# A graph network's edge loop on one core: node one-hots in one instruction, further blocks in a pass of their own, TensorE unrolled by two groups

### Which function is being tuned?

```python
def _L1_gnn_ref(x, edge_index, edge_attr, W1, b1, W2, b2, W_ih, b_ih, W_hh, b_hh):
    src, dst = edge_index[0], edge_index[1]
    m = jnp.concatenate([x[src], x[dst], edge_attr], axis=-1)
    m = jax.nn.relu(m @ W1.T + b1) @ W2.T + b2
    aggr = jnp.zeros_like(x).at[dst].add(m)
    # then a GRU cell of aggr and x
x = _layernorm(x + _L0_gnn_ref(x, edge_index, edge_weight, L0_gnn_W, L0_gnn_b), axis=-1)
x = _layernorm(x + _L1_gnn_ref(x, edge_index, edge_weight1, ...), axis=-1)
```

### What was edited?

`node_hot` (128x5x64) is made by one comparison of the lane numbers with `dst_rel`, that is `dst` minus its group's base, which one subtraction makes for all edges before the loop. A reduction over the five tiles gives `hot_sum` (128x64), and the row of counts is one product with it, not five. The dummy product `ps_mark` that reported the end of the gathers is gone; the last gather reports it. The branches and what they enclose are gone from the loop: `further_blocks`, a block of instructions behind it, goes over all groups again for them, if there is one at all. SyncE and TensorE have loop bodies of two groups, no longer four; the rows that SyncE loads have two buffers, not four. VectorE keeps four groups to a body, and loads four numbers for them, not twelve; TensorE loads none, SyncE two per body. GpSimd's and ScalarE's parts of the loop are as they were.

```diff
-        dst_rows = sb("m_dst_rows", [C, S, GE], I32)
-        attr_rows = sb("attr_rows", [9, S, GE], BF16)
-        b_rows = sb("b_rows", [C, S + 1, 3 * HD], BF16)
+        dst_rows = sb("m_dst_rows", [C, 2, GE], I32)
+        attr_rows = sb("attr_rows", [9, 2, GE], BF16)
+        b_rows = sb("b_rows", [C, 2, 3 * HD], BF16)
...
+        def sum_at_nodes(pe, h):
+            pe.matmul(ps_sum[0:1, h, C:2 * C], ones[:, 0:1], hot_sum[:, h, :], start=True, stop=True)
+            for j in range(G):
+                last = pe.matmul(ps_sum[:, h, 0:C], hidden[:, h, j, :], node_hot[:, h, j, :], start=(j == 0), stop=(j == G - 1))
+            return last
+        def make_node_hot(dve, h, rel):
+            return dve.tensor_tensor(node_hot[:, h, :, :], lane_row[:, 0:C].unsqueeze(1).to_broadcast([P, G, C]),
+                                     rel.unsqueeze(2).to_broadcast([P, G, C]), ALU.is_equal)
+        def make_hot_sum(dve, h):
+            return dve.tensor_reduce(hot_sum[:, h, :], node_hot[:, h, :, :].rearrange("p j c -> p c j"), AX_X, ALU.add)
...
         def _(sp):
...
-                wait(sp, gathered, g - (S - 1))
...
-                extra_blocks(sp, here, extra)
-            over_groups(sp, NG, body, lambda g0, n: load_blocks(sp, rel_tab, regs, g0, n))
+                wait(sp, gathered, g - 1)
...
+            over_groups(sp, NG, body, lambda g0, n: load_bases(sp, rel_tab, regs, g0, n), slots=2)
...
         def _(dve):
...
-                for j in range(G):
-                    last = dve.tensor_scalar(node_hot[:, slot, j, :], lane_row[:, 0:C], start, cols(dst_f, g * G + j, 1),
-                                             ALU.add, ALU.is_equal)
-                last.then_inc(made, 1)
...
+            def nodes_of(g, h):
+                make_node_hot(dve, h, cols(dst_rel, g * G, G)).then_inc(node_made, 1)
+                dve.wait_ge(node_made, g + 1)
+                make_hot_sum(dve, h).then_inc(node_hot_made, 1)
...
+            rel = dst_rel.rearrange("p (a b) -> p a b", b=G)
+            dve.tensor_tensor(rel, rel, base_col[:, :].unsqueeze(2).to_broadcast([P, NG, G]), ALU.subtract).then_inc(cleared, 1)
...
-                extra_blocks(dve, blocks[s + 2], extra)
                 if not is_first(g):
-                    make_node_hot(g - 1, 1 - h, cols(base_col, g - 1, 1), node_hot_made)
-                    add_pre(*last_of(g, s, use))
+                    nodes_of(g - 1, 1 - h)
+                    pre(*last_of(g, s, use))
                     if not (isinstance(g, int) and g < 2):
-                        keep_first(g - 2, h, blocks[s])
-                    sum_extras(g - 1, blocks[s + 1])
-            over_groups(dve, NG, body, lambda g0, n: load_blocks(dve, rel_tab, regs, g0, n))
+                        keep(g - 2, h, bases[s])
...
         def _(pe):
...
-                    for j in range(G):
-                        pe.matmul(ps_sum[0:1, slot, C:2 * C], ones[:, 0:1], node_hot[:, slot, j, :], start=(j == 0), stop=(j == G - 1))
...
-                extra_blocks(pe, blocks[s + 2], extra)
-                pe.matmul(ps_mark[:, 0:1], ones_bf[:, :], ones_bf[:, 0:1], start=True, stop=True).then_inc(gathered, 1)
...
+                gather_b(pe, h, h).then_inc(gathered, 1)
                 if not is_first(g):
-                    sum_blocks(g - 1, 1 - h, blocks[s + 1])
-            over_groups(pe, NG, body, lambda g0, n: load_blocks(pe, rel_tab, regs, g0, n))
+                    sum_group(g - 1, 1 - h)
+            over_groups(pe, NG, body, slots=2)
...
+def over_extra_blocks(eng, rel_tab, regs, body):
+    eng.load(regs[0:1], rel_tab[0:1, 0, NG + 1:NG + 2])
+    last = eng.snap(regs[0]).with_bounds(min_val=0, max_val=(1 << 30) - 1)
+    total = eng.snap(eng.snap(last & 0x1FFFF) + (last >> 17))
+    with eng.If(total > 0):
+        with eng.Fori(0, NG) as g:
...
```

More of the change, by code:

```diff
@@ L190, in program @@
         counts_row = tables[0:1, 0:2 * NB_ROWS].bitcast(F32)
[L191 removed]
+        messages(nc, dst, attr9, lane_row, base_col, base_lane, block_col, ones, src_flat, src_hi, src_lo, weight, dst_f, c_parts, rel_tab, sums, counts_row, tables[:, 2 * NB_ROWS:], a_dram, b_dram)
         update(nc, eps, x1_dram, x1T_dram, sums, counts_row, tables, src_flat, edge_cols[:, :, :].rearrange("p a b -> p (a b)"), W2_T, b2_row, Wih_x, Whh_x, out)
@@ L1122, in _, with load_bases, messages @@
             sp.wait_ge(stored[1], 64 * (NU // 2))
[L1125 to L1150, removed]
+def load_bases(eng, rel_tab, regs, g0, count):
+    eng.load(regs[0:count], rel_tab[0:1, 1, bass.ds(g0 + 2, count)])
+    return [eng.snap(r).with_bounds(min_val=0, max_val=N - 1) for r in regs[0:count]]
+def over_extra_blocks(eng, rel_tab, regs, body):
[4 more added lines that the diff above has]
+        with eng.Fori(0, NG) as g:
+            eng.load(regs[1:2], rel_tab[0:1, 0, bass.ds(g + 2, 1)])
+            eng.load(regs[2:3], rel_tab[0:1, 1, bass.ds(g + 2, 1)])
+            v = eng.snap(regs[1]).with_bounds(min_val=0, max_val=(1 << 30) - 1)
+            base = eng.snap(regs[2]).with_bounds(min_val=0, max_val=N - 1)
+            x0 = eng.snap(v & 0x1FFFF)
+            x1 = eng.snap(x0 + (v >> 17))
+            with eng.Fori(x0, x1) as x:
+                k = (x - x0 + 1).with_bounds(min_val=1, max_val=KB - 1)
+                body(g, x, k, (base + k * C).with_bounds(min_val=0, max_val=N - 1))
+def messages(nc, dst, attr9, lane_row, base_col, base_lane, block_col, ones, src_flat, src_hi, src_lo, src_f, dst_rel, c_parts, rel_tab, sums, counts_row, spare, a_dram, b_dram):
     with ExitStack() as ctx:
@@ L1168, in messages @@
+        dst_hot = spare[0:C, 2 * S * G * HD + 4 * G * C:2 * S * G * HD + 4 * G * C + 2 * GE].rearrange("p (a b) -> p a b", a=2)
         hidden = src_flat[:, 0:4 * G * HD].bitcast(F32).rearrange("p (a b c) -> p a b c", a=2, b=G)
         ps_pre = ctx.enter_context(nc.psum_tensor("ps_pre", [P, 2, 1024], F32))
-        ps_sum = ctx.enter_context(nc.psum_tensor("ps_msum", [P, 3, 512], F32))
-        ps_mark = ctx.enter_context(nc.psum_tensor("ps_mark", [P, 512], F32))
-        rows_in = [sem(f"edge_rows_in{s}") for s in range(S)]
+        ps_sum = ctx.enter_context(nc.psum_tensor("ps_msum", [P, 2, 512], F32))
@@ new lines, in attribute_terms, with gather_b @@
+        def attribute_terms(pe, slot, h):
+            for j in range(G):
+                pe.matmul(ps_pre[:, h, j * HD:(j + 1) * HD], attr_rows[:, slot, j * P:(j + 1) * P], c_parts[:, :],
+                          start=j in (0, 4), stop=False, skip_group_check=True)
+        def gather_b(pe, slot, h):
+            for j in range(G):
+                for i in range(3):
+                    last = pe.matmul(ps_pre[:, h, j * HD:(j + 1) * HD], dst_hot[:, h, j * P:(j + 1) * P],
+                                     b_rows[:, slot, i * HD:(i + 1) * HD], start=False, stop=False, skip_group_check=True)
+            return last
@@ new lines, in make_hot_sum, with add_pre, add_sums @@
+        def make_hot_sum(dve, h):
+            return dve.tensor_reduce(hot_sum[:, h, :], node_hot[:, h, :, :].rearrange("p j c -> p c j"), AX_X, ALU.add)
+        def add_pre(dve, s, h):
+            return dve.tensor_tensor(hidden[:, h, :, :], split3(ps_pre[:, h, 0:G * HD], G), a_rows[:, s, :, :], ALU.add)
+        def add_sums(dve, h, start):
+            here = cols(sums, start, C)
+            there = counts_row[:, bass.ds(start, C)]
+            dve.tensor_tensor(there, there, ps_sum[0:1, h, C:2 * C], ALU.add)
+            return dve.tensor_tensor(here, here, ps_sum[:, h, 0:C], ALU.add)
@@ new lines, in relu @@
+        def relu(act, h):
+            return act.activation(hidden[:, h, :, :], hidden[:, h, :, :], ACT.Relu)
+        every_group(nc, dst, attr9, base_lane, base_col, dst_rel, b_dram, a_dram, rel_tab, dst_rows, attr_rows, b_rows, dst_hot, src_i, a_rows, sums, counts_row, src_f, src_hi, src_lo,
+                    attribute_terms, gather_b, sum_at_nodes, make_node_hot, make_hot_sum, add_pre, add_sums, relu)
+        further_blocks(nc, dst, attr9, base_lane, block_col, dst_rel, b_dram, a_dram, rel_tab, dst_rows, attr_rows, b_rows, dst_hot, hot_at, rel_at, src_i, a_rows, src_f,
+                       attribute_terms, gather_b, sum_at_nodes, make_node_hot, make_hot_sum, add_pre, add_sums, relu)
@@ L1173, in messages, with every_group, sem @@
+def every_group(nc, dst, attr9, base_lane, base_col, dst_rel, b_dram, a_dram, rel_tab, dst_rows, attr_rows, b_rows, dst_hot, src_i, a_rows, sums, counts_row, src_f, src_hi, src_lo,
+                attribute_terms, gather_b, sum_at_nodes, make_node_hot, make_hot_sum, add_pre, add_sums, relu):
+    with ExitStack() as ctx:
+        def sem(name):
+            return ctx.enter_context(nc.semaphore(name))
+        rows_in = [sem(f"edge_rows_in{s}") for s in range(2)]
         a_in = [sem(f"a_rows_in{s}") for s in range(S)]
@@ L1185, in _, with body @@
         def _(sp):
-            regs = [sp.alloc_register(f"msg_sp{i}") for i in range(2 * (S + 2))]
```

(168 more changed lines are left out.)

28 lines of the change are left out of this document (10 added, 18 removed).

### What did one profiled run look like?

One profiled execution on the slowest core, in us unless ns is written; L12 is line 12 of the kernel. 1 busy time (PEld: TensorE's weight loads), 2 busy tenths in 40 slices (PEclk: granted clock), 3 DMA queues, 4 the chain that ended last, 5 costly groups with the idle time before them and its releaser, 6 DMA issues. The chain is left out here.

```text
span 11339.4 us, 231284 instructions
## 1 busy us (share of the span) xinstructions
PE 8316.1 (73%) x62880; PEld 6382.4 (56%) x62881; DVE 5922.5 (52%) x18169; ACT 2173.3 (19%) x7321; POOL 7690.3 (68%) x7653
## 2 busy tenths in 40 slices
PE   4777755655555665566566665999999999999999
PEld 3666633333333333333355554888888888888885
DVE  6999953333333333333399985444444444444443
ACT  0000011111111111111277751111111111111111
POOL 3666657777777777777755541777777777777771
PEclk9999965556555555655555555555555555555555
DMA  6500022222222222222244432333333333333331
GB/s 247 233 0 0 0 61 77 77 77 75 75 74 76 76 74 75 75 75 75 69 111 111 111 95 79 90 86 86 86 87 86 86 86 86 87 86 86 86 82 34
DMA packets 614478, 946.79 MB, mean 83 GB/s; under 512 B 191566, under 2 KB 368073, under 8 KB 614189
## 3 DMA queue, kind: packets, MB, share of 16 engines
q1 hardware_dynamic: 414442, 637.16, 19.3%
q0 software_dynamic: 200000, 309.20, 9.8%
HBM read 688.50 MB, written 257.25 MB: 83 GB/s over the span
## 5 line engine op out<-in xcount | busy, mean ns | idle before, releaser
L1209 POOL DMA_INDIRECT tables<-a_half,src_i x3125 | 3049.4, 976 | 1270.8 <-issue 948.2
L811 POOL DMA_INDIRECT moved<-tables,place x3125 | 3149.7, 1008 | 1020.9 <-issue 949.9
L780 PE MATMUL ps_place<-place_hot,ones_bf 128*128 128x392 bf16 (+3 forms) x4996 | 1169.5, 383 | 1557.4 <-DVE place_hot L743 1557.3
L780 PEld LDWEIGHTS ps_place<-place_hot,ones_bf 128*128 128x128 bf16 x4996 | 553.7, 130 | 2223.6 <-DVE place_hot L743 1915.5
L1330 PE MATMUL ps_msum<-tables,src_cols 128*128 128x64 f32 x6250 | 1497.9, 427 | 0.0
L1330 PEld LDWEIGHTS ps_msum<-tables,src_cols 128*128 128x128 f32 x6250 | 1380.4, 329 | 136.6 <-issue 136.6
L1234 DVE TENSOR_TENSOR src_cols<-ps_pre,tables 128x640 f32<-128x640 f32 x625 | 515.1, 824 | 1703.7 <-DMA tables<-a_half,src_i 1701.0
L801 ACT ACTIVATE tables<-ps_rows,edge_cols 128x64 f32<-128x64 f32 x3125 | 709.8, 319 | 3373.4 <-DMA moved<-tables,place 3302.4
L550 POOL TENSOR_TENSOR tables<-hi_hot,edge_cols 128x490 f32<-128x490 bf16 x625 | 854.0, 1367 | 472.0 <-DVE hi_hot L559 472.0
L725 DVE CAST place<-place_f 128x5 int32<-128x5 f32 x625 | 110.2, 176 | 2015.7 <-DMA moved<-tables,place 2015.4
L1311 ACT ACTIVATE src_cols<-src_cols 128x640 f32<-128x640 f32 x625 | 460.4, 737 | 3491.1 <-DVE src_cols L1234 3491.1
(11 more groups left out here) (218 smaller groups left out, 11671.8 us busy)
## 6 DMA issues: line engine op xcount, KB each, us to landing
dst_rows<-in_dst SPq DMA_DIRECT2D x625, 320.0 KB, 3.5
tables<-moved SPq DMA_DIRECT2D x723, 162.5 KB, 2.2
moved<-sums SPq DMA_DIRECT2D x180, 650.0 KB, 11.0
m_dst_rows<-in_dst SPq DMA_DIRECT2D x625, 160.0 KB
moved<-tables,place POOLq DMA_INDIRECT x3125
tables<-a_half,src_i POOLq DMA_INDIRECT x3125
b_rows<-b_half SPq DMA_DIRECT2D x625, 48.0 KB
attr_rows<-attr_parts SPq DMA_DIRECT2D x625, 11.2 KB
```

The costliest lines, as they stand in the source:

```text
L780: return pe.matmul(ps_place[:, j0:j1, :], stationary[:, :], hot, start=False, stop=False, skip_group_check=True)
L811: pool.indirect_dma_start(out=moved[:, :], out_offset=bass.IndirectOffsetOnAxis(ap=place[:, s, j:j + 1], axis=0), in_=rows[:, s, j, :], in ...
L1209: pool.indirect_dma_start(out=a_rows[:, s, j, :], out_offset=None, in_=a_dram[:, :], in_offset=bass.IndirectOffsetOnAxis(ap=src_i[:, s, j: ...
```

### How fast was the old version?

| what | value |
|---|---|
| time, median of three | 11348.1 us |
| profiled execution: its time / its span | 11341.3 us / 11339.4 us |
| the message loop (about 7050 to 11060 us) | some 4000 us, 6.4 us a group |
| in 9000 to 10000 us: TensorE busy | 938.4 us |
| VectorE busy | 429.4 us |
| ScalarE busy | 130.1 us |
| GpSimd busy | 762.6 us |
| granted TensorE clock there | 0.50 |
| mean DMA busy share there | 0.31 |

### What happened to the run time?

New time over old: 1.027, so slower.

The kernel after took 11651.9 us, the median of eight runs, against 11346.0 us for the kernel before, also of eight; the ratio is 1.027, with a 95% interval of 1.0259 to 1.0281. It is 306 us slower. The profiled execution took 11660.3 us, its span is 11658.5 us.

What follows compares the result with a forecast made beforehand. The prediction took GpSimd's five gathers a group and their issue to bound the message loop. 11348 + 7 (shifted comparison) + 5 (subtraction, test, barriers) - 5 (freer start and tail) = 11355 us, range 11280 to 11395.

Steps and rivals of the forecast that it cites:

- the most likely outcome: Whole kernel: within 0.2% of before, chance 0.51; faster by over 0.2% 0.25, slower by over 0.2% 0.24.
- The bound: Message loop: GpSimd sets the pace, five gathers of 976 ns plus some 0.30 us issue each, 6.40 us a group, untouched.
- The contact between VectorE and GpSimd: Message loop: a gather starting while the dst comparison runs takes 1.19 us, not 0.94; some 112 us in the loop.
- the same phase: Message loop: the comparison still follows the addition by the same three instructions, so it meets the gathers as before.
- What can reach GpSimd is VectorE: Message loop: only VectorE can delay gathers; about 0.24 us in three groups of four, from the dst comparison.
- work beside the path: Message loop: five node one-hot comparisons (765.4 us) become one comparison and one reduction, on a VectorE busy 43%.
- the subtraction over all edges, the second pass's test and its barriers: Work added by the change: may add some 5 us.
- The shorter register load: VectorE's table load, once in four groups: shifts the fourth group's comparison, perhaps into a gather; 0 to 37 us more, say 7.
- a freer start and tail: Start and tail of the kernel: 5 us less.
- The strongest way to the other side: Message loop: with two row buffers or without branches, the comparison leaves the gathers' starts; 112 us vanish, about 11240 us.

### Why was the prediction wrong?

The prediction was 11355 us (11280 to 11395) and the most likely outcome no change; the kernel after took 11651.9 us, 306 us more than before.

- The bound was right: GpSimd's five gathers and their issue set the group's time, before (6.42 us) and after (6.85 us). From the fifth group on their mean went from 976 to 1065 ns, which over 3105 gathers is the 277 us that this part of the loop lost. Another 20.7 us were lost in the first four groups. What TensorE and VectorE saved (in 8000 to 9000 us TensorE was busy 736.5 us and not 938.2, VectorE 387.8 and not 429.2) lay beside that path and became waits.
- The contact between VectorE and GpSimd was right as well: a gather that starts under the dst comparison (the scalar comparison that makes `dst_hot`) waits for its end, 0.21 to 0.24 us in three groups of four. The prediction kept that at the same phase, and it stayed there: such gathers start 0.19 us behind the comparison before and 0.20 us after, by the median.
- The step that failed: "What can reach GpSimd is VectorE", but of VectorE's instructions only the dst comparison was given a price. The new one instruction for the node one-hots was put down as work beside the path. It reads two operands from SBUF and follows the dst comparison closely, and the gather that waits for the comparison is kept out until the instruction has ended too, 0.40 us more. **That is the main cause:** with five scalar comparisons back in its place, and all the rest of the change kept, the loop from first to last addition took 4044.5 us and not 4273.3, and the kernel 11455.5 us where the kernel before took 11370.7 on that chip. With only the one instruction, and the subtraction that it needs, put into the kernel before, it took 11497.8 us against the same 11370.7.
- A second step was mis-sized: the subtraction over all edges, the second pass's test and its barriers were given 5 us. The first four groups alone cost 20.7 us more, since the first gather waited for the subtraction (3.06 us) and the third took 25.00 us beside the two memsets behind it. Every kernel here with the subtraction has both, and the kernel before neither; how the subtraction brings the long one about stays open. With the five comparisons back, the kernel was still 85 us above before: without its main error the prediction would have been too low as well.
- The trace of before held the sign. In layer 0 a like instruction with two SBUF operands stretches a scatter, with no dst comparison before it; 332 scatters that start within 0.4 us behind it take over 1.0 us. Timeline of the kernel before:

```profile
5042.18 0.67 DVE L743 TENSOR_TENSOR place_hot<-lane_row,src_cols 128x490 bf16<-128x490 bf16 x1
5042.23 1.46 POOL L811 DMA_INDIRECT moved<-tables,place  x1 [0.31 <-issue]
```

The scatter started 0.05 us behind it and took 1.46 us, not 0.96, and ended 0.84 us after it. Not every place shows it: at 5003.42 us the scatter began 0.04 us behind the instruction and got in (0.96 us).

- The shorter register load: once in four groups VectorE's load of numbers, 2.87 us of idle time before, moved the dst comparison out of the gathers' starts, and for the shorter load the prediction gave this fourth group 0 to 37 us. The gap came down to 1.06 us, and with the one instruction the fourth group's gathers take 0.50 us more than plain ones, where they took 0.02: about 75 us over 156 groups. With the five comparisons it is 0.09 us, about 11 us more than before.
- The prediction took off 5 us for a freer start and tail, which weren't there: from the last addition to the end the kernel took 1.0 us more, and the start is the 20.7 us above.
- The strongest way to the other side, that the comparison leaves the gathers' starts and 112 us vanish, didn't happen: with two row buffers and no branches, and five comparisons as before, the gathers still started under the dst comparison and took 0.26 to 0.35 us more in three groups of four.
- With the one instruction and the reduction placed ahead of the dst comparison, the kernel took 11373.1 us against 11370.7: the loss is one of order as much as of instruction. From the fifth group on this order is 29.5 us faster than the kernel before, for its gathers wait less (966 ns in the mean, not 976); the start takes 19.8 us of that back. What TensorE and VectorE save is worth nothing there either, for the gathers and their issue bound it.

The Trainium skill, "SBUF — State Buffer", section "Who interferes with whom", says that VectorE and GpSimd share one pair of SBUF ports as an exclusive lock, and that which was issued first decides who waits; by that rule the traces agree for gathers well behind: in the kernel before, all that start 0.07 to 0.35 us behind the comparison wait until it has ended. Around its start they don't follow it so plainly: before, most gathers that start up to 0.06 us behind it take 0.94 to 0.96 us, and after, one that starts 0.04 us ahead of it takes 1.81 us. The same section says that `tensor_tensor` with two SBUF inputs meets only GpSimd instructions that read SBUF, and, as an inference, that it doesn't hold up the writing of descriptors. Here it held up indirect DMAs, which take their indices from SBUF (1.17 us for 0.94 where the one instruction stood ahead of the dst comparison); whether it is this read that waits, no run here shows. It also says that `tensor_reduce` on this chip never contends, and the traces agree: with the five comparisons back, 623 gathers started under the reduction, and each took 0.94 to 0.96 us.

### What carries over to other kernels?

Where GpSimd's indirect DMAs set the pace, price every VectorE instruction that can run when one of them starts, and mind their order. A scalar comparison of 0.53 us with one of two SBUF operands (0.47 us) right behind it acted as one hold and cost 0.5 to 0.7 us a group; with the two-operand one first and a 0.7 us reduction between them it was 0.2 us or less. Two scalar comparisons in a row, or a scalar one behind a two-operand one, let the waiting DMA in between. Look at the start too: the work ahead of a loop can hold the first DMAs (25.00 us here) and take away the lead that the buffers give. Fewer, larger VectorE instructions are no gain by themselves: five scalar comparisons of 0.98 us together let the gather in, one of 0.47 us with two SBUF operands didn't. Before blaming the engine that a profile names as releaser, look which semaphore value the program waits for, whether that engine's end merely falls together with a landing, and whether the wait survives where the two are apart.

### What did the runs show of the hardware?

- An indirect DMA held up by VectorE ended 0.82 to 0.84 us after the end of the last instruction that held it (9010.88 after 9010.05, 9002.96 after 9002.14, 9010.46 after 9009.63), whatever the length of the wait; the first gather, held by the subtraction, ended 0.87 us after it; with five scalar comparisons behind the dst comparison it was 0.84 to 0.91 us after the latter.
- Which starts get in isn't one number. In layer 0 of the kernel before, no scatter that started less than 0.045 us behind the two-operand instruction waited and all from 0.12 to 0.4 us behind did; between the two, some did and some didn't. Behind the dst comparison, starts up to 0.061 us passed (0.94 us) but for one at 0.021 us; with the two-operand instruction next, none passed, not even one 0.002 us behind (1.76 us).
- What follows decides. A waiting DMA got in at the end of a scalar comparison that another scalar one followed (410 gathers of the kernel before), and at the end of a two-operand one that a scalar one followed (255 scatters). It didn't at the end of a scalar comparison that a two-operand one followed (617 of 619 gathers of the kernel after).
- A gather that started 0.12 us before two memsets of 10.56 us took 25.00 us, past 2.58 us in which VectorE was idle; with the one instruction alone in the kernel before, one that started 1.12 us into the first of them took 23.75 us. In the kernel before, gathers beside the same memsets took 0.94 to 0.96 us. The cause is open.
- A waiting gather lost to an instruction that started 0.09 us after the first hold had ended, with a 128x64 comparison in between. How long the gap must be stays open.
- The reduction of 320 elements a partition, strided over five tiles, took 0.70 us, the comparison that writes the same 320 elements 0.47 us.
- TensorE's granted clock stayed at 0.50, the lower of the two levels (1.2 GHz), in the message loop, though its busy time in 8000 to 9000 us fell from 938.2 to 736.5 us.
